# Order of PE's work inside a step of the second layer: the next unit's B ahead of the experts' block from step 5 on

## The chip, the core and the metric

The kernel runs on one core of a Trainium2 chip. The time is device microseconds of one execution, and the lower it is the better. The engines have the names of the profile: PE (TensorE matmul), PEld (its weight load), DVE (VectorE), ACT (ScalarE), POOL (GpSimd), SP (SyncE, which here only issues DMAs).

## What is computed

Eight sequences of 1024 tokens with 128 channels run through two layers. Each layer is a selective state space model (a gated scan along the tokens with 256 channels and 16 states) whose output is multiplied by the silu of a mixture of experts and added to the input:

```python
xn = _layernorm(x)
s = ssm(xn)            # conv, silu, dt, B, C; h = exp(dt * A) * h + dt * x * B; y = sum over states of h * C
g = _silu(ffn(xn))     # layer 1: 4 of 16 small experts;  layer 2: 1 of 8 experts, 128 -> 512 -> 128
x = x + s * g
```

In the second layer the experts are computed after sorting: the tokens of a sequence are scattered by their expert into 15 blocks of 128 rows, each block goes through `relu(x @ w1 + b1) @ w2 + b2` with the weights of one expert, and the rows are gathered back.

## The kernel before, in words

**Units and steps.** For a sequence there are 32 units of scan, one for each half of the channels (128 partitions) and each of the 16 states, over 1024 tokens. The program's body of a sequence has 32 steps k = 0 to 31, and in step k unit k is scanned. Bodies are numbered like = -1 to 16. Bodies 0 to 7 scan the eight sequences in layer 1 and bodies 8 to 15 in layer 2. Beside the scan of its own sequence a body carries the back end of the sequence before ("back": normalize, turn, project out) and the front end of the next one ("front": turn, conv, projections, dt). In the text a sequence of layer 2 has the number of its body, 8 to 15, and u7 is unit 7 of the sequence spoken of.

**A unit's way.** PE makes B of a unit (`pe_b`, L969: two matmuls that spread one row of B over 128 partitions into `b_ps`, of which there are two). DVE multiplies it by u (`dve_inject`, L1020) and scans it (`dve_scan`, L1035) with the decay that ACT made (`act_core`, L1003, three units ahead). POOL multiplies the scan's result by C (L1042), and PE adds that up in `y_ps` with transposes (`pe_y`, L987), two steps behind. `pe_b` in step k makes B of unit k+1, and may begin when the scan of unit k-1 is done.

**The experts' block.** In layer 2 (`pe_blocks`, `act_blocks`) block i takes two steps. In step 2i PE does YT: it turns the tokens of block i (L391) and makes the second product of block i-1 (L395, L397). ACT drains that with L417 and L419. In step 2i+1 PE does H: the first product of block i (L405), which ACT drains with the four relus of L424. YT of block i waits until ACT has drained H of block i-1, and H of block i until ACT has drained YT of block i. All of this goes through one PSUM bank, `side_ps0`.

**The side work.** `pe_side` holds the back and front work of a step, and in layer 2 all of it goes through the other bank, `side_ps1`. In order of its steps it is: tr0, tr1 (0, 1), logits (2), yT0 (3), x00 (4), yT2 (5), x01 (6), ranks (7), yT1 (8), x10 (9), yT3 (10), x11 (11), z0 (12), out0 (13), z1 (14), out1 (15), dt00 (16), z2 (17), z3 (18), dt01 (19), proj0 (20), proj1 (22), dt10 (23), dt11 (25). The x are convolutions (L507, drained by ACT L645), yT turns (L1101, drained by ACT L1179), z gates (L514, ACT L650), dt (L550, ACT L669 and L670), ranks (L521 to L528, drained by DVE L826 to L838). `fill` makes PE wait until the previous use of the bank has been drained. Body 15 has no front, so only yT and out are left of it there.

**The order on each engine** is written out by hand. Each engine runs its queue strictly in that order. For PE two tables decide it: `AFTER_B` says in which steps the side work stands behind B, and `BLOCKS_AFTER_B` in which steps the block does. In a step PE's row is: the block (where the step is not in BLOCKS_AFTER_B), the side work (not in AFTER_B), B of the next unit, the side work (in AFTER_B), the block (in BLOCKS_AFTER_B), y. ACT's row in a step is always: the drain of the block (`act_blocks`), the drains and sums of the back end (`act_back`, with the row sums L1187 and the squares L1195 in steps 3 to 6), the drains of the front end (`act_front`), the silus in steps 12 and 19 (`act_silu`), norms, and last the decay of unit k+3 (`act_core`).

Of the kernel before, what the change touches and what calls it, by code (L numbers as in the profile page):

```python
# [35 lines left out]
UNITS = 2 * NS  # L36
# [22 lines left out]
def build(nc, T, out):  # L59
    ctx = ExitStack()  # L60
    with ctx:
# [179 lines left out]
        AT = [{n: k for k, n, _ in FRONT[f] + BACK[f]} for f in range(3)]  # L241

        AFTER_B = [{0, 1, 2, 3, 4, 13, 15, 17, 19, 21, 23, 25}, {0, 1, 3, 8, 14, 15, 16, 17, 22, 23}, set()]
        BLOCKS_AFTER_B = {14, 15, 20, 21, 22}
        FFN_AT = (12, 2)

        FFN = [(FFN_AT[0] + 2 * j, f"score{j}", 0) for j in range(TILES)] \
# [7 lines left out]
        def plan(like):  # L255

            return 2 if like in (-1, 2 * SEQS) else 0 if layer_at(like + 1) == 0 else 1
# [4 lines left out]
        def layer_at(seq):  # L262
            return None if seq < 0 or seq >= 2 * SEQS else int(seq >= SEQS)
# [118 lines left out]
        def pe_blocks(pe, B, s, k):  # L382
            i = k // 2
            if k % 2 == 0 and i <= BLOCKS:
                if i >= 1:
                    taken(pe, B, f"H{i - 1}")
                if i < BLOCKS:
                    pe.wait_ge(block_in[i % 2], 16 * block_count(s, i))
                bank, done = fill(pe, B, f"YT{i}")
                if i < BLOCKS:  # L390
                    mm = pe.transpose(bank[:, DM:DM + P], block_x[i % 2][:, :], ident[:, :])  # L391
                if i >= 1:
                    n = i - 1
                    for m in range(FB):
                        pe.matmul(bank[:, 0:DM], hidden[n % 2][:, m * P:(m + 1) * P],  # L395
                                  expert[n % 2][:, FF + m * DM:FF + (m + 1) * DM], start=(m == 0), stop=False)
                    mm = pe.matmul(bank[:, 0:DM], ones_row[:, :], expert[n % 2][0:1, 2 * FF + FB:2 * FF + FB + DM],  # L397
                                   start=False, stop=True)
                mm.then_inc(done, 1)
            if k % 2 == 1 and i < BLOCKS:  # L400
                pe.wait_ge(expert_in[i % 2], 16 * block_count(s, i))
                taken(pe, B, f"YT{i}")
                bank, done = fill(pe, B, f"H{i}")
                for m in range(FB):
                    mm = pe.matmul(bank[:, m * P:(m + 1) * P], expert[i % 2][:, m * P:(m + 1) * P], block_xT[i % 2][:, :],  # L405
                                   start=True, stop=True)
                mm.then_inc(done, 1)
# [864 lines left out]
        def _(pe):  # L1272
# [28 lines left out]
            def pe_side(pe, g, like, k):  # L1301

                if like >= 1:
                    pe_back(pe, (g, like), layer_at(like - 1), g - 1, (like - 1) % 2, k)
                if like + 1 < 2 * SEQS:
                    layer, s = local(g + 1, like + 1)
                    pe_front(pe, (g, like), layer, s, g + 1, (like + 1) % 2, k)

            def body(g, like):
                for k in range(UNITS):  # L1310
                    late = k in AFTER_B[plan(like)]
                    if layer_at(like) == 1 and k not in BLOCKS_AFTER_B:
                        pe_blocks(pe, (g, like), g - SEQS, k)
# [10 lines left out]
                    if late:  # L1324
                        pe_side(pe, g, like, k)
                    if layer_at(like) == 1 and k in BLOCKS_AFTER_B:
                        pe_blocks(pe, (g, like), g - SEQS, k)
# [275 lines left out]
```

## Time and profile before

| | us |
|---|---|
| median of 3 runs | 2283.3 |
| lowest and highest run | 2279.14 and 2287.56 |
| the profiled execution | 2279.21 |
| its span, first to last instruction | 2277.4 |

The profile is of one execution. Engine busy times are shares of its span; durations of single operations are read from the timeline of the trace, which starts its clock at the first instruction. Sequences 8 to 14 carry the same work in the same order, so one of them (number 10, from 1417.97 us on) stands for the others here.

### The profile page before, as it was taken

To read this page: it belongs to the slowest core of one execution; us is meant where nothing else is said; L and a number is where in the kernel's file an instruction comes from. 1 tells how busy PE (TensorE), PEld (TensorE's weight loads), DVE (VectorE), ACT (ScalarE), POOL (GpSimd) and SP (SyncE) were. 2 spreads that over 40 slices of the span, in tenths; PEclk is the share of its full clock that TensorE was granted. 3 is DMA by queue.
4 is the path that set the end of the run, shared out by engine and by line. 5 is a ranking of instruction groups with operands and counts; after the bars stand their busy time and mean duration, and the time that the engine had idled before them with its cause. 6 is when DMAs were issued, how large, how long until landed. Compare 5 with 4: busy or idle time off the path is not lost.

```text
span 2277.4 us, 34349 instructions
## 1 busy us (share of the span) xinstructions
PE 1897.5 (83%) x10872; PEld 1375.7 (60%) x10872; DVE 2068.7 (91%) x1934; ACT 1504.2 (66%) x2922; POOL 1762.7 (77%) x835
## 2 busy tenths in 40 slices
PE   7787878888787887877699897997989979799786
PEld 3455656555565665555376676765766667576675
DVE  4699899999999899998899999998999999999997
ACT  4567575756657564764758768787686876868653
POOL 1569697887879787888968868778687787877875
PEclk9898999989898998989799898998989999899798
DMA  3344444544444444444566656665665666666674
GB/s 83 111 160 148 159 154 159 172 158 160 163 152 151 165 153 156 160 152 154 173 207 231 217 201 218 214 226 202 216 214 195 222 214 221 200 214 213 204 245 157
DMA packets 193996, 414.04 MB, mean 182 GB/s; under 512 B 21329, under 2 KB 105617, under 8 KB 193809
## 3 DMA queue, kind: packets, MB, share of 16 engines
q1 hardware_dynamic: 187760, 402.46, 52.7%
q0 software_dynamic: 4096, 8.40, 1.2%
q8 instruction: 95, 1.56, 0.3%
q10 hardware_dynamic: 1952, 0.87, 0.1%
q14 instruction: 93, 0.75, 0.1%
HBM read 387.14 MB, written 24.51 MB: 181 GB/s over the span
## 4 chain that ended last, share of the span: by engine, by line
PE 35%; issue 19%; POOL 19%; DVE 13%; ACT 10%; POOLq 0%; DVEq 0%; ACTq 0%; DMA 0%
POOL weighted L1042 11%; PE y_ps L987 8%; PE side_ps L507 6%; DVE hs L1035 5%; DVE b_ps L1020 4%; PE b_ps L969 4%; PE side_ps L405 3%; PE side_ps L395 2%; PE side_ps L514 2%; POOL dt L1084 2%; ACT decay L1003 1%; PE side_ps L1111 1%; PE side_ps L550 1%; PE side_ps L397 1%; POOL decay L946 1%
## 5 line engine op out<-in xcount | busy, mean ns | idle before, releaser
L1042 POOL TENSOR_TENSOR weighted<-hs,c_sb 128x1024 f32<-128x1024 f32 x512 | 1236.3, 2419 | 412.1 <-DVE hs L1035 346.7
L1035 DVE TENSOR_TENSOR_SCAN hs<-decay,b_ps 128x1024 f32<-128x1024 f32 x480 | 1095.6, 2283 | 21.1 <-DVE b_ps L1020 0.5
L1020 DVE TENSOR_TENSOR b_ps<-u,b_ps 128x1024 f32<-128x1024 f32 x480 | 581.7, 1212 | 80.3 <-PE b_ps L969 50.6
L987 PE MATMUL y_ps<-ident,weighted 128*128 128x128 f32 x4096 | 594.5, 293 | 16.5 <-POOL weighted L1042 14.7
L987 PEld LDWEIGHTS y_ps<-ident,weighted 128*128 128x128 f32 x4096 | 524.6, 153 | 98.7 <-POOL weighted L1042 26.0
L1003 ACT ACTIVATE decay<-dt,A 128x1024 f32<-128x1024 f32 x480 | 548.0, 1145 | 38.6 <-DVE hs L1035 37.6
L969 PE MATMUL b_ps<-parts,spread 96*128 96x512 bf16 x960 | 316.0, 413 | 138.6 <-DVE hs L1035 131.1
L507 PE MATMUL side_ps<-xnT,conv_mm 128*128 128x512 f32 x512 | 243.9, 621 | 0.9 <-ACT dt L1179 0.7
L969 PEld LDWEIGHTS b_ps<-parts,spread 96*128 96x128 bf16 x960 | 84.2, 102 | 237.8 <-DVE hs L1035 136.7
L507 PEld LDWEIGHTS side_ps<-xnT,conv_mm 128*128 128x128 f32 x512 | 98.3, 200 | 106.3 <-issue 101.1
L405 PE MATMUL side_ps<-block_xT,expert 128*128 128x128 f32 x960 | 145.2, 301 | 12.8 <-ACT block_y L419 12.1
L645 ACT ACTIVATE xl<-side_ps,conv_b 128x512 f32<-128x512 f32 x64 | 43.9, 686 | 169.3 <-PE side_ps L507 169.3
L405 PEld LDWEIGHTS side_ps<-block_xT,expert 128*128 128x128 f32 x960 | 134.9, 217 | 18.2 <-ACT block_y L419 10.3
L424 ACT ACTIVATE values<-side_ps,expert 128x128 f32<-128x128 f32 x224 | 63.5, 364 | 62.9 <-PE side_ps L405 62.9
L627 ACT ACTIVATE xn<-x_tok,nmr,rstd 128x128 f32<-128x128 f32 x124 | 50.9, 482 | 73.1 <-POOL nmr L634 73.1
L1029 DVE TENSOR_TENSOR_SCAN hs<-b_ps,decay 128x1024 f32<-128x1024 f32 x32 | 73.2, 2288 | 28.0 <-POOL decay L946 20.5
L573 PEld LDWEIGHTS side_ps<-values,expert 128*128 128x128 f32 x512 | 70.9, 203 | 36.9 <-ACT expert L735 28.3
L417 ACT ACTIVATE block_xT<-side_ps 128x128 f32<-128x128 f32 x120 | 33.1, 276 | 85.7 <-PE side_ps L397 82.1
L558 PE MATMUL side_ps<-keys,xnT 128*128 128x512 f32 x128 | 72.0, 645 | 20.7 <-ACT dt L670 15.7
L573 PE MATMUL side_ps<-values,expert 128*128 128x128 f32 x512 | 73.4, 290 | 17.1 <-ACT expert L735 17.1
L424 ACT ACTIVATE keys<-side_ps,expert 128x128 f32<-128x128 f32 x256 | 72.5, 365 | 14.1 <-PE side_ps L405 13.1
L946 POOL TENSOR_TENSOR decay<-u,decay 128x1024 f32<-128x1024 f32 x32 | 75.7, 2364 | 0.2 <-DMA decay<-bc_rows 0.2
(188 smaller groups left out, 2938.3 us busy)
## 6 DMA issues: line engine op xcount, KB each, us to landing
c_sb<-bc_rows SPq DMA_DIRECT2D x512, 512.0 KB, 4.0
expert<-in_experts SPq DMA_DIRECT2D x120, 578.0 KB, 4.1
decay<-bc_rows SPq DMA_DIRECT2D x32, 512.0 KB, 4.9
block_x<-sorted_x SPq DMA_DIRECT2D x120, 64.0 KB, 2.4
sorted_y<-block_y SPq DMA_DIRECT2D x120, 64.0 KB
x_tok<-in_x SPq DMA_DIRECT2D x8, 512.0 KB, 4.4
x_back<-in_x SPq DMA_DIRECT2D x8, 512.0 KB, 5.6
x<-x_back SPq DMA_DIRECT2D x8, 512.0 KB, 3.3
```

What stands on the lines that cost most here:

```text
L405: mm = pe.matmul(bank[:, m * P:(m + 1) * P], expert[i % 2][:, m * P:(m + 1) * P], block_xT[i % 2][:, :], start=True, stop=True)
L424: a = act.activation(hidden[i % 2][:, m * P:(m + 1) * P], bank[:, m * P:(m + 1) * P], ACT.Relu, bias=expert[i % 2][:, 2 * FF + m:2 * FF + ...
L507: mm = pe.matmul(bank[:, :], conv_mm[layer][:, c, tap, :], xnT[:, col:col + HALF], start=(tap == 0), stop=(tap == TAPS - 1))
L573: mm = pe.matmul(bank[:, 0:DM], scoredT[j % 2][:, m * P:(m + 1) * P], values[:, m, :], start=(m == 0), stop=(m == 3))
L946: pool.tensor_tensor(pool_inject[:, :], u[:, c, :], pool_inject[:, :], ALU.mult).then_inc(pool_inject_ready, 1)
L969: mm = pe.matmul(b_ps[kb % 2][:, cols], spread[:, n, :], parts[side][:, cols], start=True, stop=True)
L987: mm = pe.matmul(y_ps[:, cols], weighted[third(kr)][:, cols], ident[:, :], is_transpose=True, start=(layer == 1 and n == 0 and j % 4 == 0) ...
L1003: act.activation(decay[ka % 4][:, :], dt[p if own else 1 - p][:, c, :], ACT.Exp, scale=A[layer][:, c, n:n + 1]).then_inc(decay_ready, 1)
L1020: dve.tensor_tensor(b_ps[k % 2][:, :], u[:, c, :], b_ps[k % 2][:, :], ALU.mult).then_inc(inject_ready, 1)
L1029: dve.tensor_tensor_scan(hs[third(k)][:, :], b_ps[k % 2][:, :], pool_inject[:, :], 0.0, ALU.mult, ALU.add)\
L1035: dve.tensor_tensor_scan(hs[third(k)][:, :], decay[k % 4][:, :], b_ps[k % 2][:, :], 0.0, ALU.mult, ALU.add)\
L1042: pool.tensor_tensor(weighted[third(k)][:, :], hs[third(k)][:, :], c_sb[k % 4][:, :], ALU.mult)\
```

## The change

One line changes. In the second layer the block stands behind B, and behind the side work of its step too, in every step from 5 on; steps 14, 15, 20, 21 and 22 had that order already. Steps 0 to 4 and everything in layer 1 stay.

```diff
         AFTER_B = [{0, 1, 2, 3, 4, 13, 15, 17, 19, 21, 23, 25}, {0, 1, 3, 8, 14, 15, 16, 17, 22, 23}, set()]
-        BLOCKS_AFTER_B = {14, 15, 20, 21, 22}
+        BLOCKS_AFTER_B = set(range(5, UNITS))
         FFN_AT = (12, 2)
```

PE in steps 9 and 10 of body 8 (H of block 4 and the convolution x10 in step 9, YT of block 5 and yT3 in step 10), before:

```order
L405 MATMUL side_ps0<-block_xT0,expert0 128x128 x4
L507 MATMUL side_ps1<-xnT,conv_mm1 128x512 x4
L969 MATMUL b_ps0<-parts0,spread 128x512 x2
L987 MATMUL y_ps<-ident,weighted1 128x128 x8
L391 MATMUL side_ps0<-ident,block_x1 128x128
L395 MATMUL side_ps0<-expert0,keys 128x128 x4
L397 MATMUL side_ps0<-expert0,ones_row 128x128
L1101 MATMUL side_ps1<-ident,zs1 128x128 x4
L969 MATMUL b_ps1<-parts0,spread 128x512 x2
L987 MATMUL y_ps<-ident,weighted2 128x128 x8
```

PE at the same place in the changed kernel:

```order
L507 MATMUL side_ps1<-xnT,conv_mm1 128x512 x4
L969 MATMUL b_ps0<-parts0,spread 128x512 x2
L405 MATMUL side_ps0<-block_xT0,expert0 128x128 x4
L987 MATMUL y_ps<-ident,weighted1 128x128 x8
L1101 MATMUL side_ps1<-ident,zs1 128x128 x4
L969 MATMUL b_ps1<-parts0,spread 128x512 x2
L391 MATMUL side_ps0<-ident,block_x1 128x128
L395 MATMUL side_ps0<-expert0,keys 128x128 x4
L397 MATMUL side_ps0<-expert0,ones_row 128x128
L987 MATMUL y_ps<-ident,weighted2 128x128 x8
```

H (L405) and YT (L391 to L397) have moved behind the side work and behind B, and stay ahead of y; nothing is added or taken away.

ACT at the same two steps, whose row is the same in both kernels, from the drain of H of block 4 to the drain of yT3:

```order
L424 ACTIVATE keys<-side_ps0,expert0 128x128 x4
L300 REGISTER_ALU
L645 ACTIVATE xl0<-side_ps1,conv_b1 128x512
L56 REGISTER_ALU
L1003 ACTIVATE decay0<-dt1,A1 128x1024
L56 ISA
L300 REGISTER_ALU
L417 ACTIVATE block_xT1<-side_ps0 128x128
L419 ACTIVATE block_y0<-side_ps0 128x128
L300 REGISTER_ALU
L1179 ACTIVATE dt0<-side_ps1 128x512
```

The block's drain (`side_ps0`) stands ahead of the side work's drain (`side_ps1`) of the same step, and that does not move. The rows of DVE, POOL and SP are the same in both kernels as well.

## Rows read from the trace of the kernel before

**Rows 1.** The page: span and instructions; an engine's busy us, share, instructions

```profile
span 2277.4 us, 34349 instructions
PE 1897.5 (83%) x10872; PEld 1375.7 (60%) x10872; DVE 2068.7 (91%) x1934; ACT 1504.2 (66%) x2922; POOL 1762.7 (77%) x835
```

**Rows 2.** Busy time, sequences 8 to 14: stretch, us, PE, PEld, DVE, ACT, POOL, PEclk

```profile
1137.54:2137.04 999.50, 886.30 (x5371) 669.24 (x5371) 927.51 (x834) 740.87 (x1635) 791.55 (x398) 0.93 0.64 213
```

**Rows 3.** DVE's waits in layer 2 (1127 to 2277 us): us, times, longest

```profile
DVE b_ps L1020 <- PE b_ps L969: 34.4, 46, 3.5
...
DVE b_ps L1020 <- ACT decay L1003: 10.2, 10, 1.7
DVE zs L1090 <- PE y_ps L987: 7.5, 8, 4.5
```

**Rows 4.** Timeline of PE, sequence 10, steps 9 and 10: start, us, engine, line

```profile
1455.56 1.06 PE L405 MATMUL side_ps<-block_xT,expert 128*128 128x128 f32 x8
1456.45 3.60 PE L507 MATMUL side_ps<-xnT,conv_mm 128*128 128x512 f32 x8
1459.89 0.60 PE L969 MATMUL b_ps<-parts,spread 96*128 96x512 bf16 x2
1460.32 1.04 PE L987 MATMUL y_ps<-ident,weighted 128*128 128x128 f32 x8
1461.20 0.27 PE L391 MATMUL side_ps<-ident,block_x 128*128 128x128 f32 x1
...
1462.29 0.48 PE L397 MATMUL side_ps<-expert,ones_row 1*128 1x128 f32 x2
1462.71 0.65 PE L1101 MATMUL side_ps<-ident,zs 128*128 128x128 f32 x4
```

**Rows 5.** Timeline of ACT, the same steps; in brackets its idle time and releaser

```profile
1456.65 1.15 ACT L424 ACTIVATE keys<-side_ps,expert 128x128 f32<-128x128 f32 x4
1460.09 0.69 ACT L645 ACTIVATE xl<-side_ps,conv_b 128x512 f32<-128x512 f32 x1 [2.29 <-PE side_ps L507]
...
1462.81 0.28 ACT L417 ACTIVATE block_xT<-side_ps 128x128 f32<-128x128 f32 x1 [1.00 <-PE side_ps L397]
1462.99 0.27 ACT L419 ACTIVATE block_y<-side_ps 128x128 f32<-128x128 f32 x1
1463.40 0.60 ACT L1179 ACTIVATE dt<-side_ps 128x512 f32<-128x512 f32 x1
```

**Rows 6.** Timeline of ACT, step 6: first and last of four squares' eight rows

```profile
1444.77 0.53 ACT L1195 ACTIVATE scrap<-zs,out_mean 128x256 bf16<-128x256 f32 x1
...
1446.64 0.21 ACT L1195 ACTIVATION_READ_ACCUMULATOR scrap<-zs,out_mean 128x1 f32 x1
```

**Rows 7.** Timeline of DVE, steps 7 and 8: B of u8 taken, ranks drained, scan

```profile
1451.14 1.21 DVE L1020 TENSOR_TENSOR b_ps<-u,b_ps 128x1024 f32<-128x1024 f32 x1
1452.25 0.21 DVE L826 TENSOR_TENSOR marks<-side_ps,tile_sizes 128x64 f32<-128x64 f32 x1
...
1453.92 0.22 DVE L838 SCALAR_TENSOR_TENSOR place<-first_slot,side_ps 128x64 f32<-128x64 f32 x1
...
1454.86 2.28 DVE L1035 TENSOR_TENSOR_SCAN hs<-decay,b_ps 128x1024 f32<-128x1024 f32 x1
```

**Rows 8.** Timeline of ACT: from a drain past the silus, steps 12 and 19

```profile
1472.83 0.60 ACT L650 ACTIVATE zs<-side_ps 128x512 f32<-128x512 f32 x1 [0.62 <-PE side_ps L514]
...
1478.06 1.15 ACT L1003 ACTIVATE decay<-dt,A 128x1024 f32<-128x1024 f32 x1
...
1502.56 0.68 ACT L670 ACTIVATE dt<-side_ps,dt_b 128x512 f32<-128x512 f32 x1
...
1508.82 1.15 ACT L1003 ACTIVATE decay<-dt,A 128x1024 f32<-128x1024 f32 x1
```

**Rows 9.** Timeline of DVE: where u22 and u25 of sequence 10 wait

```profile
1510.16 1.23 DVE L1020 TENSOR_TENSOR b_ps<-u,b_ps 128x1024 f32<-128x1024 f32 x1 [0.69 <-ACT decay L1003]
...
1524.76 1.23 DVE L1020 TENSOR_TENSOR b_ps<-u,b_ps 128x1024 f32<-128x1024 f32 x1 [0.99 <-PE b_ps L969]
```

## The prediction

> **What bounds the kernel now.** I read the page first, then the sums by stretch, DVE's waits, and last the timeline of one sequence on PE, ACT and DVE. The page [rows 1] has DVE busy for 91% of the span, so time is saved or lost only where DVE stands still or stops standing still. The change touches bodies 8 to 15. Sequences 8 to 14 take 999.5 us, 142.8 each, and DVE is busy for 927.5 of them [rows 2]; 72 us, or 10.3 per sequence, are idle. Of DVE's waits in all of layer 2, 34.4 us in 46 pieces end with a B from PE (L969), 10.2 with a decay from ACT and 7.5 with the last y of a half from PE [rows 3]. The 34.4 us are what the change reaches for, and they are the most that it can win directly.
>
> The next thing to see is that PE is no idle helper. In steps 7 to 20 its row in the timeline is nearly without gaps: in steps 9 and 10 each group starts where the one before ends [rows 4]. ACT at the same place has holes of 2.29 and 1.00 us in which it waits for PE [rows 5]. So PE sets the pace of the side work, and ACT has each bank drained before PE asks for it again. That second fact is what the change alters.
>
> **The change part by part.** No instruction is added or removed. From the starts in [rows 4] I take what each group holds PE's queue for: a convolution 3.44 us (1456.45 to 1459.89), B 0.43, y 0.88, YT 1.51 (1461.20 to 1462.71), H 0.89; a yT about 0.48 (0.65 less the usual overlap of 0.17). An H ends 0.17 and a YT 0.06 after its slot. ACT's drains [rows 5] cost 1.15 us for H, 0.45 for YT (1462.81 to 1463.26), 0.69 for a convolution, 0.60 for a yT.
>
> What is gained: in 21 of a sequence's steps B moves ahead of a block and so 0.9 or 1.5 us earlier. DVE's 34.4 us of waits for B (about 4.9 a sequence) would go, if nothing else moved.
>
> What is lost: ACT's row did not move, and it drains the experts' bank ahead of the side bank in every step. Before, PE filled them in that same order. Now PE fills the side bank first, and ACT, in order, stands before the drain of a block that PE has not made yet, while the side bank is full and waiting. There is one bank for all side work, so the next side item waits for that drain. Worked out for steps 9 and 10 from the start of x10: B is out at 3.87, H ends at 4.93, its drain runs from 4.97 to 6.12, the drain of x10 to 6.7, and yT3 starts at 6.75. PE had its y done at 5.64, so it idles 1.1 us. From yT3: B until 0.91, YT ends at 2.49, its drain at 2.98, that of yT3 at 3.5, and x11 starts at 3.55. Together 10.3 us from x10 to x11. Before it was 6.26 (1456.45 to 1462.71) plus yT3 0.48, B 0.43, y 0.88 and H 0.89, or 8.9. Two steps thus cost 1.4 us more on the path that carries the side work, and B, which stands behind the side work, goes with it.
>
> I walked sequence 10 through in this way, each duration from the timeline, each start the latest of the engine's last end, the bank and the data. The end of the side bank's drain comes later than before by:
> - yT2 (step 5) 2.1 us. B of u6 waits for a scan; H2 used to fill that pause and now stands behind it.
> - x01 (step 6) 4.4. YT3 ends about 1.8 us after x01, and behind its drain ACT still has the squares, 2.08 us [rows 6], ahead of x01's drain.
> - yT1 4.1, x10 5.6, yT3 6.0, x11 7.1, z0 (step 12) 7.5.
> - dt00 (step 16) 7.0, since YT8's wait for the drain of H7 is now hidden; z2 8.2, z3 9.2, dt01 (step 19) 10.3.
>
> DVE feels it at these places. The ranks item waits for x01's drain and B of u8 waits behind it: u8 is taken at about 1453.35 in place of 1451.14 [rows 7], 2.2 us late. In step 8 yT1 needs the ranks drained by DVE (L826 to L838, 1.9 us after u8's multiply), and YT4 now stands behind that wait. B of u12 is behind x11: 4.7 late in all; u13 5.2, u14 6.1; the last y of the first half (L1090) 7.3; u20 7.9. In step 19 ACT goes from dt01's drain (end 1503.24) through the silus to the decay of u22 (end 1509.97) in 6.73 us [rows 8], and u22 already waited 0.69 for that decay [rows 9]. There is no slack there: dt01's drain, 10.3 late, makes u22 10.2 late. The same stretch after z0 (1473.43 to 1479.21, 5.8 us) delays the decay of u15 by 7.5; it has 2.5 us of slack against u15, which is itself 6 late, so it just holds.
>
> In steps 23 to 31 side work is thinner. B of u24 is 0.9 earlier and the 0.99 wait of u25 [rows 9] halves, but DVE's L871 then waits about 0.6 longer for ACT's exp behind H11 and dt10. YT13 to YT15 stand behind drains or loads in both orders. I take zero for this stretch, between -2 and +1.5. Body 15 has no front end, only six short side items; between -1 and +1, I take zero. Layer 1 has no blocks: zero. SP's loads of the next block wait for YT's drain and come up to 5 us later; each block's H comes later too, and C of a unit is loaded three units (10 us) ahead, so I cost them at nothing; if that cover failed, it would be more loss, not less.
>
> The sum: 7 sequences times 10.2 us is 71.4. On the profiled execution (2279.2) that gives 2350.6; this execution is 4.1 below the median of the three runs, so I forecast 2354.7, rounded to 2355.
>
> A rule of the Trainium skill speaks for the change as much as against it. "Perfetto Trace Analysis", section Matmuls, has independent groups of matmuls rotate through PSUM banks, so that draining one overlaps the matmuls of the next. By that rule the two banks alternate in the new order as in the old one, nothing stalls, and the result is the first rival below. The drains in [rows 5] do overlap PE's next group today, so this trace agrees for the order of before.
>
> **The rivals.** First, **faster**: the waits for B vanish and nothing replaces them. It needs ACT to have the side bank drained by the time PE has done its y and comes to the next side item. For it: ACT idles (busy 740.9 of 999.5 us [rows 2]), and steps 14, 15 and 20 to 22 have this order already. Against it: those steps have side items that DVE drains, or a pause around them, and ACT's idle time is in front of the block's drain, which is where it would be stuck. The turning point is a drain of the side item that ends before y does (5.64 in the walk above; I find 6.7). It would give up to 34.4 less, some 28 of it within reach (the rest are single long waits at u0 and u7): 2251 to 2255.
>
> Second, **milder**: the ladder of delays runs as far as z0, but a part is taken back where PE has pauses (steps 5, 14, 16) or my starts are too late by some tenths each; 3 to 7 us a sequence, 21 to 49 in all: 2304 to 2332.
>
> Third, **worse**: PE's pauses of one to two us in nearly every step lower its granted clock. It was 0.93 over these sequences [rows 2]. PE was busy for 886 us there; at a mean of 0.85 that work takes 83 us longer, and with about half of it on the delayed path this adds 40: about 2395. The Trainium skill, "TensorE: Matmul & The Clock Gate", section HAM oscillation, tells of pauses between bursts of matmuls that bring the clock down, again and again; by it this rival gains weight, and without it the forecast stands.
>
> Fourth, **no change**: the B waits won and the stalls added cancel within 0.5%. Nothing points to it but the chance of two errors. That the change does not do what it says is out: PE's row shows the new order in all bodies of layer 2, and no other engine's row differs.
>
> **How the numbers follow.** Forecast 2355 (2335 to 2380): 0.60. Milder: 0.16. Worse: 0.11. No change: 0.04. Faster: 0.09. The range runs from 2312, inside the milder case, to 2388, short of the worse one's centre. What lies outside is about 0.2. A change of 0.5% (11 us) is about what a measurement of this kernel can tell from none: faster by more 0.09, within it 0.05, slower by more 0.86.
>
> **What the new profile would show.** If the steps hold: a sequence of layer 2 takes about 153 us in place of 143; DVE's waits for B of PE grow from 34.4 to some 80 us, with the longest regular ones at u8 and u12 (near 2 us each), at u14 and at u20 to u22; waits for y at L1090 grow to 2 us a sequence; and a new row appears in PE's waits, side groups (L507, L1101, L514, L550) that wait for ACT's L645, L1179, L650 and L670. ACT's waits for L397 and L405 grow. If instead PE shows no waits for those drains, the mechanism is wrong and the first rival holds. If PE's granted clock in layer 2 falls well below 0.9, the third has a part.

## The result and the profile after

| | us |
|---|---|
| before, median of 4 runs on the same chip | 2281.45 |
| after, median of 4 runs (2340.65 to 2357.34) | 2348.72 |
| ratio, 95% interval | 1.0278 [1.0249, 1.0307] |
| the profiled execution after | 2344.03 |

The change makes the kernel 2.8% slower. The page of the changed kernel, its span and its busy us, answers to [rows 1]:

```profile
span 2342.2 us, 34349 instructions
...
PE 1921.4 (82%) x10872; PEld 1387.4 (59%) x10872; DVE 2050.7 (88%) x1934; ACT 1499.2 (64%) x2922; POOL 1762.4 (75%) x835
```

The span has grown by 64.8 us. Sequences 8 to 14 as one stretch, with the columns of [rows 2]:

```profile
1138.30:2200.32 1062.02, 906.23 (x5371) 676.75 (x5371) 911.72 (x834) 735.83 (x1635) 791.30 (x398) 0.93 0.63 201
```

They take 1062.0 us in place of 999.5: 62.5 of the 64.8 us lie here, 8.9 per sequence (151.7 in place of 142.8). Another 0.8 lies ahead of them and 1.5 in body 15. PEclk is 0.93, as before. DVE's idle time is 150.3 us in place of 72.0, so 78.3 more, while its busy time is 15.8 less with the same 834 instructions. The second number was not in my sum; the last section comes back to it.

What DVE waits for in the second layer (us in all, times, longest), against [rows 3]:

```profile
DVE b_ps L1020 <- PE b_ps L969: 95.0, 73, 6.5
DVE zs L1090 <- PE y_ps L987: 17.4, 8, 4.5
DVE sp_e L871 <- ACT x_tok L698: 12.4, 7, 1.8
...
DVE b_ps L1020 <- ACT decay L1003: 4.1, 6, 0.8
```

The change was to take away the waits for B. It made 95.0 of 34.4 us, and 17.4 of 7.5 in the waits for y. PE's waits in the same stretch tell why:

```profile
PE side_ps L521 <- ACT xl L645: 12.8, 7, 2.2
...
PE side_ps L537 <- ACT dt L670: 10.9, 7, 1.6
...
PE side_ps L1101 <- ACT xl L645: 6.9, 7, 1.0
PE side_ps L514 <- ACT xl L645: 6.6, 7, 0.9
PE side_ps L514 <- ACT zs L650: 5.9, 7, 0.8
```

Each row is of side items that find the side bank not yet drained, once in each of the seven sequences. (L521 is the ranks, L1101 a yT, L514 a z, L537 a projection.) The next fence is PE in steps 9 and 10 of sequence 10, against [rows 4]:

```profile
1477.15 3.70 PE L507 MATMUL side_ps<-xnT,conv_mm 128*128 128x512 f32 x8
1480.69 0.60 PE L969 MATMUL b_ps<-parts,spread 96*128 96x512 bf16 x2
1481.13 1.05 PE L405 MATMUL side_ps<-block_xT,expert 128*128 128x128 f32 x8
1482.02 1.04 PE L987 MATMUL y_ps<-ident,weighted 128*128 128x128 f32 x8
1484.00 0.66 PE L1101 MATMUL side_ps<-ident,zs 128*128 128x128 f32 x4 [0.94 <-ACT xl L645]
...
1487.53 3.70 PE L507 MATMUL side_ps<-xnT,conv_mm 128*128 128x512 f32 x8
```

And ACT in step 9, against [rows 5]:

```profile
1482.22 1.15 ACT L424 ACTIVATE keys<-side_ps,expert 128x128 f32<-128x128 f32 x4 [4.08 <-PE side_ps L405]
1483.24 0.71 ACT L645 ACTIVATE xl<-side_ps,conv_b 128x512 f32<-128x512 f32 x1
```

This is the mechanism in one picture. x10 is ready in its bank at about 1480.9. ACT is idle for 4.08 us, but its next instruction is the drain of H4, which PE makes only behind B. The drain of x10 starts at 1483.24, and yT3 waits 0.94 us for it. From x10 to x11 it is 10.38 us; before it was 8.95.

### The profile page after: what moved, and what is told of

The parts are those of the page before. It is cut to its first block, busy times and chain, and to the rows that moved or that the text cites. A ratio compares the mean times of both kernels' runs of the same rounds, so it can differ in the third digit from the quotient of the medians.

```text
span 2342.2 us, 34349 instructions
## 1 busy us (share of the span) xinstructions
PE 1921.4 (82%) x10872; PEld 1387.4 (59%) x10872; DVE 2050.7 (88%) x1934; ACT 1499.2 (64%) x2922; POOL 1762.4 (75%) x835
## 4 chain that ended last, share of the span: by engine, by line
PE 37%; POOL 18%; issue 17%; ACT 13%; DVE 10%; DMA 1%; POOLq 0%; ACTq 0%; SPq 0%; DVEq 0%
POOL weighted L1042 10%; PE y_ps L987 7%; PE side_ps L507 6%; DVE hs L1035 4%; PE b_ps L969 4%; PE side_ps L405 3%; DVE b_ps L1020 3%; PE side_ps L395 3%; POOL dt L1084 2%; PE side_ps L514 2%; PE side_ps L550 2%; PE side_ps L397 1%; PE side_ps L537 1%; POOL u L1075 1%; ACT keys L424 1%
## 5 line engine op out<-in xcount | busy, mean ns | idle before, releaser
L1042 POOL TENSOR_TENSOR weighted<-hs,c_sb 128x1024 f32<-128x1024 f32 x512 | 1236.3, 2418 | 476.6 <-DVE hs L1035 395.5
L1035 DVE TENSOR_TENSOR_SCAN hs<-decay,b_ps 128x1024 f32<-128x1024 f32 x480 | 1095.9, 2283 | 21.1 <-DVE b_ps L1020 0.5
L987 PE MATMUL y_ps<-ident,weighted 128*128 128x128 f32 x4096 | 603.4, 296 | 17.1 <-POOL weighted L1042 16.8
L1003 ACT ACTIVATE decay<-dt,A 128x1024 f32<-128x1024 f32 x480 | 549.3, 1148 | 38.0 <-DVE hs L1035 37.1
L405 PEld LDWEIGHTS side_ps<-block_xT,expert 128*128 128x128 f32 x960 | 145.3, 221 | 33.1 <-issue 13.3
L405 PE MATMUL side_ps<-block_xT,expert 128*128 128x128 f32 x960 | 149.4, 307 | 12.2 <-ACT block_y L419 12.2
L645 ACT ACTIVATE xl<-side_ps,conv_b 128x512 f32<-128x512 f32 x64 | 44.1, 688 | 126.0 <-PE side_ps L507 126.0
```

Source lines behind the costliest of these rows:

```text
L987: mm = pe.matmul(y_ps[:, cols], weighted[third(kr)][:, cols], ident[:, :], is_transpose=True, start=(layer == 1 and n == 0 and j % 4 == 0) ...
L1003: act.activation(decay[ka % 4][:, :], dt[p if own else 1 - p][:, c, :], ACT.Exp, scale=A[layer][:, c, n:n + 1]).then_inc(decay_ready, 1)
L1035: dve.tensor_tensor_scan(hs[third(k)][:, :], decay[k % 4][:, :], b_ps[k % 2][:, :], 0.0, ALU.mult, ALU.add)\
L1042: pool.tensor_tensor(weighted[third(k)][:, :], hs[third(k)][:, :], c_sb[k % 4][:, :], ALU.mult)\
```

## The experiments

All twelve kernels have the instructions of the kernel before, in another order. Each ratio is to runs of the kernel before on the same chip.

### One: ACT's drains follow PE's new order (e1_act_follows)

```diff
 (relative to the changed kernel)
-                    if layer_at(like) == 1:
+                    if layer_at(like) == 1 and not (k >= 5):
                         act_blocks(act, (g, like), g - SEQS, k)
...
                         act_front(act, (g, like), layer, s, g + 1, (like + 1) % 2, k)
+                    if layer_at(like) == 1 and (k >= 5):
+                        act_blocks(act, (g, like), g - SEQS, k)
```

> The changed kernel, and ACT drains in the order in which PE now fills: in layer 2 from step 5 on the drain of the block stands behind the drains of back and front work of the step. Nothing else moves. My theory (ACT, in order, stands before the drain of a block that PE has not made yet while the one side bank is full): the stalls of PE for ACT's drains go, DVE's waits for B fall from 95 us to at most the 34 of before, and the time is 2255 to 2285 us, ratio 0.99 to 1.00 to the kernel before. Rival one (the block itself comes too late, and what hangs on the experts' chain or on y behind it is what costs): ACT's order does not matter much, 2330 to 2350 us. Rival two (half of each): near 2310.

Measured: 2303.25 us, ratio 1.009 [1.006, 1.012]. The waits of PE for L645, L670 and L650 ahead of side items are gone, which bears the mechanism out: two thirds of the loss of 2.8% go with the mismatch between the order in which PE fills the two banks and the order in which ACT drains them. But I had expected nearly all of it. PE's waits in this run:

```profile
PE side_ps L405 <- ACT block_y L419: 29.6, 16, 3.2
PE side_ps L1101 <- DVE place L838: 20.0, 7, 3.7
```

In the changed kernel the first was 11.7 us, and in the kernel before 12.1. The second is the pause of step 8, in which yT1 waits for the ranks to be drained; YT4 used to lie in it and now stands behind it.

### Two: the blocks of steps 5 and 8 back in front (e9_fill_pauses)

```diff
 (relative to experiment one; ACT follows the same set)
-        BLOCKS_AFTER_B = set(range(5, UNITS))
+        BLOCKS_AFTER_B = set(range(5, UNITS)) - {5, 8}
```

> ACT follows PE's order, as in e1_act_follows, and the block stands ahead again in steps 5 and 8. That earlier run (2303.25 us, 1.009 of before) left some 18 us of loss. Its trace has PE waiting 20.0 us for DVE's ranks (7 pieces of up to 3.7 us) with nothing of the block left to fill that pause, and H2 no longer fills the pause of step 5. Theory A: the residual is these two unfilled pauses. With H2 and YT4 ahead again each gives back what its group takes (0.9 and 1.5 us a sequence), 7 x 2.4 = 17 us: 2285 to 2293, ratio 1.000 to 1.003. Rival B: the residual is the block's chain, which runs later in all other steps, or the decays of ACT behind it: it stays at 2299 to 2306.

Measured: 2294.64 us, ratio 1.003 [1.0013, 1.0048]. That is theory A, though 1.6 us above its range in time; rival B gave 2299 or more. PE's wait for the ranks (L1101 for L838) has fallen from 20.0 to 4.1 us. DVE's waits in this run show what is left:

```profile
DVE b_ps L1020 <- ACT decay L1003: 16.9, 14, 2.1
DVE b_ps L1020 <- PE b_ps L969: 13.8, 29, 1.3
...
DVE zs L1090 <- PE y_ps L987: 9.2, 7, 1.3
...
DVE sp_e L871 <- ACT x_tok L698: 6.3, 7, 0.9
```

Here the waits for B have really fallen, from 34.4 to 13.8 us (one more piece of 6.7 us, at u0 of sequence 11, carries no releaser; it waits 3.5 us in the kernel before), and the kernel is still not faster than before. Decays, y and the low tokens have come in their place. So even the clean form of the idea wins nothing.

### Three to five: the steps one stretch at a time (e2_steps_5_13, e3_steps_16_19, e4_steps_23_31)

```diff
 (three kernels, each relative to before)
-        BLOCKS_AFTER_B = {14, 15, 20, 21, 22}
+        BLOCKS_AFTER_B = {14, 15, 20, 21, 22} | set(range(5, 14))
+        BLOCKS_AFTER_B = {14, 15, 20, 21, 22} | set(range(16, 20))
+        BLOCKS_AFTER_B = {14, 15, 20, 21, 22} | set(range(23, UNITS))
```

> The change in steps 5 to 13 alone (beside the five steps that had it before). My theory: the delays of u7, u8, u12, u13 and u14 appear as in the full change (5.9 us by u14, z0's drain 7 us late), and those of u20 and u21 do not; the last y and the decay behind the silus carry z0's lateness on, so 6 to 7.5 us for each of seven sequences: 2323 to 2334 us. If only the waits seen at u7 to u14 counted and were partly caught up behind: 2310. If the loss is made in steps 16 to 19: 2285.

> The change in steps 16 to 19 alone. My theory: z2, z3 and dt01 are each drained behind a block, dt01's drain is about 3 us late, and through the silus of step 19 the decay of u22, which has no slack, is 2.5 to 3.3 late: 7 times that is 18 to 23, so 2299 to 2306 us. If the two parts are not additive, because in the full change the PE queue was late already: under 2290, or over 2315.

> The change in steps 23 to 31 alone. My theory: B of u24 and u25 comes 1.3 us earlier in all, and DVE's L871 gives it back, since ACT's exp L698 stands behind the drains of H11 and dt10: between -0.5 and +0.5 us for a sequence, 2278 to 2286 us, no difference that can be measured. A rival that the gain of the waits at u24 and u25 (2.6 us in the profile before) stays: 2263. In the trace: waits of L871 for ACT's L698 near 1 to 1.8 us a sequence.

Measured: steps 5 to 13 2320.15 us, 1.0142 [1.0111, 1.0173]; steps 16 to 19 2304.69, 1.0084 [1.0055, 1.0113]; steps 23 to 31 2288.27, 1.0016 [0.9995, 1.0038]. The three add up to 2.4% of the 2.8%. The first is 3 us below its range, the second within it, the third 2 us above its range and, as expected, not to be told from the kernel before. The loss stands where side work is dense, as the walk through sequence 10 had it, and the tail of the sequence is nearly neutral. It is neutral because what u24 wins (DVE is 1.35 us earlier there) is given back one step later: L871 waits for ACT's L698 for 12.4 us in seven pieces of up to 1.8, and in the kernel before it does not wait in sequences 8 to 14.

### Six: ACT alone in the other order (e5_act_alone)

```diff
 (relative to before: PE as it was; ACT drains the block behind the side work)
+ act_blocks behind act_front in the steps from 5 on that are not in BLOCKS_AFTER_B
```

> The kernel before on PE, and only ACT changed: from step 5 on, except in steps 14, 15 and 20 to 22, ACT drains the block behind the back and front work. Now PE fills the experts' bank first and ACT drains it last, the mismatch the other way round. My theory: what counts is whether the next use of a bank comes after its drain. PE comes to the block of the next step 1.3 us after the side work (B 0.43 and y 0.88), and the side drain (0.6 to 0.7) and YT's (0.45) take about as long; an H's 1.15 longer by 0.5. So a small loss, 0 to 2.5 us a sequence: 2283 to 2303 us. If any mismatch of the two orders costs the same as the change did: 2340 or more.

Measured: 2357.47 us, ratio 1.0325 [1.028, 1.0369], at least as much as the change itself (the two intervals overlap). My theory gave 2283 to 2303 and was wrong: I thought that ACT's idle time would hide the block's later drain, since PE's order was untouched and the side items would not wait. The rival had it. PE's waits:

```profile
PE side_ps L405 <- ACT block_y L419: 46.6, 35, 2.9
PE side_ps L391 <- ACT keys L424: 32.3, 30, 2.5
```

YT waits for H's drain and H for YT's. With the block in front on PE, B and the side work wait behind it. The mismatch is symmetric: either engine alone in the other order stalls the bank that the other one fills first. Step 6 of sequence 10 shows it at its worst, first PE and then DVE:

```profile
1468.05 0.45 PE L391 MATMUL side_ps<-ident,block_x 128*128 128x128 f32 x1 [2.54 <-ACT keys L424]
...
1470.86 5.47 PE L507 MATMUL side_ps<-xnT,conv_mm 128*128 128x512 f32 x8
```

```profile
1476.87 1.23 DVE L1020 TENSOR_TENSOR b_ps<-u,b_ps 128x1024 f32<-128x1024 f32 x1 [6.97 <-PE b_ps L969]
```

### Seven and eight: only H, only YT (e6_h_only, e7_yt_only)

```diff
 (two kernels, each relative to before)
-        BLOCKS_AFTER_B = {14, 15, 20, 21, 22}
+        BLOCKS_AFTER_B = {14, 15, 20, 21, 22} | set(range(5, UNITS, 2))
+        BLOCKS_AFTER_B = {14, 15, 20, 21, 22} | set(range(6, UNITS, 2))
```

> The change for H alone (odd steps from 5 on), YT as before. My theory says that the loss needs both: with YT ahead of the side work in the even steps, ACT has H and the side item drained while PE does YT, and only YT waits for H's drain, about 0.5 us a pair of steps. 1 to 3 us a sequence: 2290 to 2306 us. If each moved block costs by itself, H has more than half of the loss (its drain is 1.15 us against 0.45): 2320 to 2330 us.

> The change for YT alone (even steps from 6 on), H as before. My theory: H of the next step (0.89 us of PE) covers the drains of YT and of the side item (1.05), so only step 6 (squares behind YT3's drain, 1.2 us beyond H3) and step 8 (YT4 behind the wait of yT1) lose, against a small gain of B: 0.5 to 2.5 us a sequence, 2287 to 2303 us. H only and YT only together then lose far less than the 64 us of the change. If the moved blocks cost one by one: 2310 to 2325 us, and the two sum to the whole.

Measured: H alone 2313.99 us, 1.0123 [1.0081, 1.0164], above its range; YT alone 2297.42, 1.0047 [1.0025, 1.0069], within it. H costs more. Its drain is four relus, 1.15 us against 0.45 [rows 5], and YT of the next step then stands in front and has to wait for it. PE's waits in the run with H alone:

```profile
PE side_ps L391 <- ACT values L424: 20.8, 34, 2.4
PE side_ps L391 <- ACT keys L424: 19.7, 34, 1.7
```

Together the halves make 1.7%, and the whole 2.8%. A reading that no run here tests by itself: in the whole, each stalled step hands its lateness to the next, and in the halves every second step can take some of it back.

### Nine: the squares out of the way (e8_squares_last)

```diff
 (relative to the changed kernel: in step 6 ACT drains x01 ahead of the back end's squares)
-                    if like >= 1:
+                    swap = like >= SEQS and k == 6
+                    if like >= 1 and not swap:
...
+                    if swap:
+                        layer, s = local(g - 1, like - 1)
+                        act_back(act, (g, like), layer, s, g - 1, (like - 1) % 2, k)
```

> The changed kernel, and in step 6 of layer 2 ACT drains x01 ahead of the four squares of the back end (2.08 us) in place of behind them. My theory: the ranks item no longer waits 2.0 us for x01's drain, the wait of u8 (2.3 us) shrinks to 0.3 or less; a part comes back at u12, since the squares still have to be done. 1 to 2 us less for each of 6 or 7 sequences: 2334 to 2342 us. If the squares have no part in it: 2348.

Measured: 2338.34 us, 1.0237 [1.0196, 1.0277], as expected; but the interval overlaps that of the change, so the times alone don't show the gain. The profile does: the wait of u8 (2.25 us in sequence 10) is gone, and by the end of a sequence DVE is 7.9 us late in place of 9.7 (medians of sequences 9 to 14). That is what the squares cost, 1.8 us a sequence.

### Ten to twelve: is anything of it worth keeping? (e10_16_24, e11_low_early, e12_tail_low)

```diff
 (each relative to before)
-        BLOCKS_AFTER_B = {14, 15, 20, 21, 22}
+        BLOCKS_AFTER_B = {14, 15, 16, 20, 21, 22, 24}            (ten)
+        BLOCKS_AFTER_B = {14, 15, 16, 20, 21, 22, 23, 24}        (eleven)
+        BLOCKS_AFTER_B = {14, 15, 16} | set(range(20, UNITS))    (twelve)
...
+                    early = k == S_SP[1][0] + 2 and like + 1 < 2 * SEQS and front_plan(like) == 1    (eleven, twelve)
+                    if early:                                    (ahead of act_blocks)
+                        act_low(act, front_plan(like), g + 1, k)
```

> The kernel before with B ahead of the block in steps 16 and 24 as well, and in no others. In the runs of steps 16 to 19 and of steps 23 to 31 DVE was 0.4 to 1.3 us early at u17 and 1.3 early at u24, and lost both again behind steps 18 to 19 and 25. Theory A: steps 16 and 24 are where B alone is late and ACT has nothing held up by it; about 0.4 + 0.9 us a sequence stay won: 2276 to 2283 us, ratio 0.995 to 0.998. Rival B: what is won is waited for at the next event that ACT or PE sets (the decay of u22, L871 for the low tokens), so that the time is that of before, ratio 0.999 to 1.001.

> The kernel before with B ahead of the block in steps 16, 23 and 24 as well, and ACT making the low tokens (L698, step 23) ahead of the drain of the block in place of behind it. In the run of steps 23 to 31 the gain at u24 (1.3 us) was given back where DVE's L871 waits for that L698. Theory A: with L698 early the waits of u24 (1.66) and u25 (0.99) go and L871 does not wait: 2 to 3 us a sequence, 14 to 20 us: 2267 to 2274, ratio 0.992 to 0.994. Rival B: the gain is given back at another event (dt10's drain, the next decay): ratio 0.998 to 1.001.

> The kernel before with B ahead of the block in steps 16 and 23 to 31 as well, and ACT making the low tokens (L698) early, as in e11_low_early. That run had the wait for L698 gone and DVE 1.4 us early at u25, and lost it again in new waits for B: 1.27 us at u26 (the convolution of dt, L550, and H12 stand ahead of it in step 25) and 1.78 us at u27 (YT13 stands ahead of B in step 26 and waits for ACT's drain of H12). Theory A: these two waits are the only thing that gives the gain back; with the block behind B in steps 25 and 26 too they go, and 1.5 to 3 us a sequence stay: 2266 to 2277 us, ratio 0.991 to 0.996. Rival B: the gain is given back at yet another event, such as DVE's L871 or L874 on shared inputs, whatever the order: ratio 0.998 to 1.001.

Measured: ten 2287.44 us, ratio 0.9999 [0.9977, 1.0021]; eleven 2286.52, 0.9992 [0.9973, 1.0011]; twelve 2283.19, 0.9995 [0.9979, 1.0011]. Three times rival B, and three times my theory of a gain fell. In each run the wait aimed at did go or shrink, and another took its place. In ten, u25 no longer waits. In five of the seven sequences the gain goes at once, in DVE's next operation. L871 waits 0.33 to 0.36 us for the low tokens, and then it is in work until about 1.1 us after POOL's L1062 has ended, the same distance as in the kernel before, though it has started earlier. Sequence 10 of ten, DVE and then POOL:

```profile
1534.34 2.65 DVE L871 SCALAR_TENSOR_TENSOR sp_e<-sp_e,x_tok 128x1024 f32<-128x1024 f32 x1 [0.33 <-ACT x_tok L698]
```

```profile
1533.79 2.12 POOL L1062 TENSOR_TENSOR u<-proj_rows,parts 32x1024 f32<-32x1024 f32 x1 [0.23 <-POOL weighted L1042]
```

In the kernel before, L1062 of sequence 10 ends at 1526.97 and L871 runs from 1525.90 for 2.15 us. In sequences 11 and 13 of ten DVE comes first: L871 takes 1.24 us and L1062 2.83 in sequence 11. There ACT stands 3.03 us before L1062 and drains H12 late, so that YT13 and B of u27 behind it are late. ACT, then PE, then DVE there:

```profile
1682.44 1.06 ACT L658 ACTIVATE mid<-u 32x1024 bf16<-32x1024 f32 x1 [3.03 <-POOL u L1062]
```

```profile
1687.03 0.30 PE L391 MATMUL side_ps<-ident,block_x 128*128 128x128 f32 x1 [3.32 <-ACT keys L424]
```

```profile
1690.39 1.23 DVE L1020 TENSOR_TENSOR b_ps<-u,b_ps 128x1024 f32<-128x1024 f32 x1 [3.82 <-PE b_ps L969]
```

In twelve B stands ahead of YT13, and DVE is 1.9 us early at the scan of u25 (median of sequences 9 to 14). The next thing is POOL's sum L1084, which DVE's clip L874 needs; DVE's waits in twelve, and the place in sequence 11:

```profile
DVE dt L874 <- POOL dt L1084: 19.2, 15, 2.0
```

```profile
1686.64 2.83 DVE L874 TENSOR_SCALAR dt<-dt 128x1024 f32<-128x1024 f32 x1 [2.02 <-POOL dt L1084]
```

In the kernel before, DVE waits 10.6 us for that sum in the second layer. In this place it does not wait, but only just. Sequence 11 of before, POOL's sum and DVE's clip:

```profile
1677.70 2.37 POOL L1084 TENSOR_TENSOR dt<-dt,sp_e 128x1024 f32<-128x1024 f32 x1
```

```profile
1680.11 2.84 DVE L874 TENSOR_SCALAR dt<-dt 128x1024 f32<-128x1024 f32 x1
```

The sum ends at 1680.07 and the clip starts at 1680.11: POOL's chain has 0.04 us of slack. Its row there is nearly full (L1062, twice L1042 and L1084, with one pause of 0.3 us), and an earlier B makes it no faster: in twelve L1062 starts beside L871 and takes 3.18 us in place of 2.13. So the regular waits ahead of u24 and u25 (the second in [rows 9]) cover a bound by POOL that is about as late as they are.

No kernel here beats the one before.

## Why the prediction was right, point by point

The forecast was 2355 us and the runs gave 2348.72, within 2335 to 2380 and slower by more than 0.5%, the case with 0.86. The steps one by one:

**The mechanism** (ACT stands before a block's drain while the side bank waits) is shown by PE's new waits above and by experiment one. The forecast of 10.3 us from x10 to x11 was 10.38.

**The ladder.** The lateness of a scan is its start less that of u4 of its own sequence, after minus before, median of sequences 9 to 14:

| | forecast | measured |
|---|---|---|
| u8 | 2.2 | 2.40 |
| u12 | 4.7 | 4.45 |
| u13 | 5.2 | 4.93 |
| u14 | 6.1 | 5.90 |
| u20 | 7.9 | 7.35 |
| u22 | 10.2 | 9.66 |
| u31 | 10.2 | 9.70 |

As medians the terms hold within 0.6 us, with the largest misses at u20 and u22, half a microsecond too much. In sequence 10, the one that was walked, the scans of u12, u22 and u31 are 5.6, 10.7 and 10.7 us late, 0.5 to 0.9 more than forecast, and over sequences 8 to 14 u31 is between 7.3 and 10.9 us late.

Part of the agreement is luck, as the first rungs were wrong in both directions. yT2's drain is 3.3 us late (median) and not 2.1, and x01's 5.0 and not 4.4. The forecast for u8 was for its multiply, which is 3.1 us late and not 2.2; the scan behind it shows 2.40 because DVE's L832, which stands between them, takes 0.17 us in place of 0.93. And in step 7 the walk used durations at the full clock. Here is its H in the changed kernel, against 1.06 us in the kernel before:

```profile
1470.59 1.92 PE L405 MATMUL side_ps<-block_xT,expert 128*128 128x128 f32 x8
```

B, H and y of that step hold PE for 3.85 us (1469.83 to 1473.68) and not for the 2.20 of the walk. That stood in no term. It takes the place of one that the walk had and that hardly came: yT1's wait for the ranks, 1.2 us in all in two pieces. From x10's drain on the steps come as worked out: z0 7.1 (7.5 forecast), dt00 6.5 (7.0), z3 8.6 (9.2), dt01 9.7 (10.3).

From dt01's drain to the decay of u22 nothing gives way, as forecast: from the end of L670 (1530.64) to the end of L1003 (1537.37) it is 6.73 us, as in [rows 8]:

```profile
1529.93 0.71 ACT L670 ACTIVATE dt<-side_ps,dt_b 128x512 f32<-128x512 f32 x1
...
1536.22 1.15 ACT L1003 ACTIVATE decay<-dt,A 128x1024 f32<-128x1024 f32 x1
```

**The tail, taken as zero,** is 0.04, but by another balance than I gave. L871 waits 1.78 us and not 0.6, a term mis-sized by a factor of three. The gain ahead of it was no larger than said: at u25's multiply DVE is 1.3 us earlier than at u22, where I had 1.4. What makes up for it is a term that I did not have: L871 itself takes 1.2 to 1.5 us in sequences 9 to 14, where it took 1.8 to 2.2. The zero was right in part by luck.

**The sum** was mis-sized: 71.4 forecast, 62.5 measured. Of the 8.9 us between them, 3.2 lie in the ladder, whose seven sequences are late by 68.2 us in all from u4 to u31. Another 8.7 come from u0 to u4, for which I had no term since nothing moves there: they are 2.1 to 2.5 us shorter in four of the seven, the same four in which DVE's small copy L811 takes 0.2 us in place of 3. And 3.0 go the other way in one place, u0 of sequence 11, whose wait for B grows from 3.5 to 6.5 us; what PE waits for there the profile does not show. Body 15, taken as zero between -1 and +1, cost 1.5. My bounds for the first rival held a slip too: 34.4 less than 2283.3 is 2249 and not 2251.

**What the profile would show.** Waits for B of some 80 us were 95.0, in 73 places in place of 46. The 15 us between are as much as DVE is busy less (15.8): where its own work is shorter and B comes no earlier, it waits longer. u12 is such a place. It waits 3.0 us where I had about 2, and 0.8 of it is what L832 saved ahead of it; u8 2.25, u21 2.17 and L1090 1.8 us were as said. PE's waits for L645, L1179, L650 and L670 came, but none at dt (L550), which I had named:

```profile
1470.91 1.23 DVE L1020 TENSOR_TENSOR b_ps<-u,b_ps 128x1024 f32<-128x1024 f32 x1 [2.25 <-PE b_ps L969]
...
1491.77 1.23 DVE L1020 TENSOR_TENSOR b_ps<-u,b_ps 128x1024 f32<-128x1024 f32 x1 [3.03 <-PE b_ps L969]
...
1520.18 1.22 DVE L1090 TENSOR_TENSOR zs<-zs,y_ps 128x1024 f32<-128x1024 f32 x1 [1.83 <-PE y_ps L987]
...
1533.25 1.23 DVE L1020 TENSOR_TENSOR b_ps<-u,b_ps 128x1024 f32<-128x1024 f32 x1 [2.17 <-PE b_ps L969]
```

**The rivals.** "Faster" rested on the side bank being drained before PE has done its y. Its turning point was 5.64 us after the start of x10. Measured, the drain of x10 (L645) ends 6.80 us after it (1483.24 and 0.71, less 1477.15), 1.2 us past it. The rule of the Trainium skill that spoke for it, "Perfetto Trace Analysis", section Matmuls, that groups rotate through PSUM banks so that a drain overlaps the next group, holds for [rows 5], and for the side bank in experiment one, where PE's waits for L645, L650 and L670 are gone. It does not hold for this change: two banks alternate here too, but the drainer takes them in another order than they are filled. "Milder" did not come. "Worse" did not come either: PEclk is 0.93 over the seven sequences in both kernels. The rule of the Trainium skill on pauses between bursts ("TensorE: Matmul & The Clock Gate", section HAM oscillation) is borne out only locally, as in step 7 above; the last section shows it.

**Where I was wrong behind the prediction:** experiment one (expected nearly all of the loss back, got two thirds), six (the wrong side of the rivals), seven (H alone, too small by 8 us), and ten to twelve (gains that were not there). The common error is in what I took as free: ACT's and POOL's rows next to the wait that was removed.

## What to carry to other kernels

Where one engine drains in order what another fills in order through a bank of each kind, the two orders are one decision: change them together or not at all, since each alone costs about as much (1.028 and 1.0325 here), even with the drainer idle a quarter of the time. Before work is moved out of the way of a wait, look at what fills a pause where it stands now, and at the next event on every other engine within the length of that wait; here the waits for B had a decay, the low tokens and a sum on POOL right behind them. And a chain should be walked from bank to bank with durations from the timeline: it gave the median of each rung within 0.6 us. But the durations themselves move with the change, here with PE's clock and with what POOL has in work, and two such errors happened to cancel.

## What was not expected of the hardware

**DVE operations wait for POOL's.** DVE's busy time in sequences 8 to 14 fell by 15.8 us with the same instructions. The lines grouped by shape show where, first before and then after (count, busy us, mean ns):

```profile
L811 DVE COPY wanted<-top 128x8 f32<-128x8 f32 x7 | 18.1, 2587 | 0.2
...
L832 DVE TENSOR_TENSOR_SCAN block_end<-ones_e,blocks_of 128x8 f32<-128x8 f32 x7 | 6.5, 927 | 0.2
```

```profile
L811 DVE COPY wanted<-top 128x8 f32<-128x8 f32 x7 | 6.9, 980 | 0.2
...
L832 DVE TENSOR_TENSOR_SCAN block_end<-ones_e,blocks_of 128x8 f32<-128x8 f32 x7 | 1.8, 254 | 0.2
```

These two are 15.9 us. A copy of 8 columns takes 0.17 us or 3 us. Only the copy's part shortens the sequences; what L832 saves is waited out at u12. Sequence 10 of before, DVE and then POOL, shows which:

```profile
1430.49 2.98 DVE L811 COPY wanted<-top 128x8 f32<-128x8 f32 x1
...
1452.75 0.93 DVE L832 TENSOR_TENSOR_SCAN block_end<-ones_e,blocks_of 128x8 f32<-128x8 f32 x1
```

```profile
1430.08 0.96 POOL L453 DMA_INDIRECT g_tok<-sorted_y,slot_of  x1 [0.30 <-issue]
1431.06 2.37 POOL L1042 TENSOR_TENSOR weighted<-hs,c_sb 128x1024 f32<-128x1024 f32 x1
...
1451.30 2.35 POOL L1042 TENSOR_TENSOR weighted<-hs,c_sb 128x1024 f32<-128x1024 f32 x1 [1.15 <-DVE hs L1035]
```

The copy ends at 1433.47, with POOL's multiply (1433.43), and the small scan at 1453.68, with the next multiply (1453.65). L826 and L829, just ahead of the scan, take their 0.2 us under the same multiply. In the changed kernel DVE comes to both places at another moment and in most sequences finds POOL between two operations: 0.18 and 0.17 us in sequence 10. The Trainium skill ("SBUF — State Buffer", section "SBUF: two separate sides") has VectorE and GpSimd share one port pair as a lock that is held for a whole instruction. It concerns a VectorE operation in a fast mode, or one with two inputs in SBUF beside a GpSimd operation that reads SBUF. The trace agrees: L832 reads two tensors in SBUF and is held, L826 reads one from PSUM and is not. Why L811 sits through a multiply that starts 0.57 us behind it stays open. It starts under an indirect DMA of POOL, and in sequence 13 of experiment one it does so too and takes 0.17 us.

So part of a delay can come back where nothing was moved. It also works the other way: in experiment nine, with u8 on time, L832 takes 0.93 or 0.94 us again in six of the seven sequences, and 2.98 in one; in experiment one it takes 2.9 to 3.0 in four. Large operations are held too. In sequences 8 to 13 of the kernel before, the clip L874 takes 0.69 us at the end of the sequence and 2.84 or 2.85 at u27, where POOL's multiply L1042 starts 0.08 us ahead of it, and the times of L871 are told in experiments ten to twelve.

**A slow stretch stands behind some pauses of PE.** In experiment six the convolution x01 took 5.47 us where it takes 3.70 in the changed kernel, after PE had stood still for 2.54 us. Windows of 10 us around it, PEclk third from the end:

```profile
1465.00:1475.00 10.00, 7.46 (x22) 4.49 (x21) 4.79 (x3) 5.80 (x21) 9.35 (x6) 0.66 0.39 125
1475.00:1485.00 10.00, 8.85 (x73) 6.57 (x71) 7.69 (x12) 5.37 (x15) 2.88 (x2) 1.00 0.54 170
```

Part of that window is at 1.2 GHz and the next is all at 2.4 GHz. In the changed kernel the pause of 2.04 us ahead of the ranks in step 7 has the same follower, 0.83 over 1465 to 1475. A pause is not all that it hangs on. In the kernel before, the granted clock is 0.65 from 1427 to 1431 although PE has stood still nowhere since 1417.98; the 16 narrow matmuls of the logits (L486, 8 columns each) came shortly before. And behind the pause of 1.26 us ahead of yT1 (1454.19) the convolution x10 takes its usual 3.60. Over sequences 8 to 14 the kernel before and the changed one do not differ (0.93), so it is a local price.
